# A graph attention kernel: the order of loads, casts and gathers in its head changed

### Which function is being tuned?

```python
h, q, k, v = (node_features @ W + b for W, b in ((Wn, bn), (Wq, bq), (Wk, bk), (Wv, bv)))
eh = edge_features @ We + be
attn_in = concatenate([q[src], k[tgt], eh], axis=-1)
hmid = leaky_relu(attn_in @ A1 + b1, 0.2)
scores = leaky_relu(hmid @ A2 + b2, 0.2)
w = softmax(scores.mean(axis=-1), axis=0)
out = segment_sum(w[:, None] * v[tgt], src, num_segments=num_nodes)
y = h + out
y = gamma * (y - mean(y)) / sqrt(var(y) + 1e-5) + beta
result = layernorm(x + y)
```

### What does the change do?

The sync engine loads the edges and targets of pairs 0 and 1 behind chunks 9 and 13 of the table, and the source indices of the next two turns behind chunks 16 and 18, instead of behind the table. The wait for the node weights and the store of bn_row that follows it move from ScalarE to the sync engine. GpSimd issues the gathers of the first 8 groups before it makes its constants. VectorE copies the folded weights without waiting for the index pattern, whose cast moves behind the table.

```diff
+AHEAD = 9, 13
+AHEAD_SRC = 16, 18
+EARLY_FIRST = 8
...
# sync engine
             for c in range(chunks):
                 table_step(c)
+                if c in AHEAD:
+                    pair_step(AHEAD.index(c), AHEAD.index(c), 0)
+                if c in AHEAD_SRC:
+                    src_load(1 + AHEAD_SRC.index(c), 1 + AHEAD_SRC.index(c))
             for c in range(chunks - XA, chunks):
                 products_out(c)
-            for m in range(1, SRC_RING):
-                src_load(m, m)
             sp.dma_start(wv_sb[:, :], wv).then_inc(s_late, 16)
             sp.dma_start(wn_sb[:, :], wn).then_inc(s_late, 16)
             for t, b in ((bv_row, bv), (bn_row, bn), (gamma_row, gamma), (beta_row, beta)):
                 row_of(sp, t, b, s_late)
+            sp.wait_ge(s_late, 16 * NODE_WEIGHTS)
+            sp.dma_start(y_dram[n_pad:n_pad + P, :], bn_row[:, :]).then_inc(s_y_init, 16)
...
             def turn(i, w, nodes):
                 for u in range(TURN_PAIRS):
-                    pair_step(u + TURN_PAIRS * i, u % 2, u // 2 + TURN_PAIRS // 2 * i)
+                    if not isinstance(i, int) or u + TURN_PAIRS * i >= len(AHEAD):
+                        pair_step(u + TURN_PAIRS * i, u % 2, u // 2 + TURN_PAIRS // 2 * i)
...
# GpSimd
+            def early(r):
+                if r > 1:
+                    pool.wait_ge(s_table, min(chunks, chunks * (r - 1) // (RING - 2)))
+                for k in range(TILES):
+                    at = r * TILES + k
+                    gather(rows[:, r, k, :], x_rows, src_i[:, 0, at:at + 1], s_rows[r])
+
+            pool.wait_ge(s_src[0], 16)
+            for r in range(EARLY_FIRST):
+                early(r)
+
             pool.iota(iota_i[:, :], [[P, P]], base=0, channel_multiplier=1).then_inc(s_iota, 1)
...
-            pool.wait_ge(s_src[0], 16)
-            for r in range(RING):
-                if r > 1:
-                    pool.wait_ge(s_table, min(chunks, chunks * (r - 1) // (RING - 2)))
-                for k in range(TILES):
-                    at = r * TILES + k
-                    gather(rows[:, r, k, :], x_rows, src_i[:, 0, at:at + 1], s_rows[r])
+            for r in range(EARLY_FIRST, RING):
+                early(r)
...
# ScalarE
             act.wait_ge(s_bias_col, 1)
-            act.wait_ge(s_late, 16 * NODE_WEIGHTS)
-            act.dma_start(y_dram[n_pad:n_pad + P, :], bn_row[:, :]).then_inc(s_y_init, 16)
...
# VectorE
             dve.memset(we_in[:, 1, 0:DE], 0.0).then_inc(s_cast, 1)
-            dve.wait_ge(s_iota, 2)
-            dve.tensor_copy(iota_f[:, :], iota_i[:, :]).then_inc(s_cast, 1)
-            dve.memset(cols[:, 12:13], EPS).then_inc(s_cast, 1)
             dve.memset(zeros_f, 0.0).then_inc(s_zeros, 1)
             dve.wait_ge(s_fold, 1)
...
             low(chunks - 1)
 
+            dve.wait_ge(s_iota, 2)
+            dve.tensor_copy(iota_f[:, :], iota_i[:, :]).then_inc(s_cast, 1)
+            dve.memset(cols[:, 12:13], EPS).then_inc(s_cast, 1)
             dve.memset(pk[:, blocks:blocks + EXTRA, :, :], 0.0).then_inc(s_cast, 1)
+            dve.wait_ge(s_cast, 3)
```

More of the change, by code:

```diff
@@ L407, in pair_step @@
                     s_edge[slot], 16)
+            for c in range(chunks):
+                table_step(c)
+                if c in AHEAD:
+                    pair_step(AHEAD.index(c), AHEAD.index(c), 0)
+                if c in AHEAD_SRC:
+                    src_load(1 + AHEAD_SRC.index(c), 1 + AHEAD_SRC.index(c))
+            for c in range(chunks - XA, chunks):
+                products_out(c)
+            sp.dma_start(wv_sb[:, :], wv).then_inc(s_late, 16)
+            sp.dma_start(wn_sb[:, :], wn).then_inc(s_late, 16)
+            for t, b in ((bv_row, bv), (bn_row, bn), (gamma_row, gamma), (beta_row, beta)):
+                row_of(sp, t, b, s_late)
+            sp.wait_ge(s_late, 16 * NODE_WEIGHTS)
+            sp.dma_start(y_dram[n_pad:n_pad + P, :], bn_row[:, :]).then_inc(s_y_init, 16)
             def node_step(i, u):
@@ L480, in _, with gather @@
         def _(pool):
+            def gather(to, source, at, s):
+                pool.indirect_dma_start(to, None, source, bass.IndirectOffsetOnAxis(at, 0)).then_inc(s, 16)
+            def early(r):
[7 more added lines that the diff above has]
+                early(r)
             pool.iota(iota_i[:, :], [[P, P]], base=0, channel_multiplier=1).then_inc(s_iota, 1)
@@ L493, in _ @@
             pool.memset(flag[:, :], 0.0).then_inc(s_const, 1)
-            def gather(to, source, at, s):
-                pool.indirect_dma_start(to, None, source, bass.IndirectOffsetOnAxis(at, 0)).then_inc(s, 16)
-            pool.wait_ge(s_src[0], 16)
-            for r in range(RING):
-                if r > 1:
-                    pool.wait_ge(s_table, min(chunks, chunks * (r - 1) // (RING - 2)))
-                for k in range(TILES):
-                    at = r * TILES + k
-                    gather(rows[:, r, k, :], x_rows, src_i[:, 0, at:at + 1], s_rows[r])
+            for r in range(EARLY_FIRST, RING):
+                early(r)
             def turn(i, w, later, of=RING):
```

### What did one profiled run look like?

How to read it: one execution, slowest core, us unless ns; L and a number is a source line. 1 busy time by engine, 2 the same in 40 slices (tenths; PEclk the granted TensorE clock), 3 DMA queues, 4 the chain that set the end, 5 groups by cost and what they waited for, 6 DMA issues and landing times.

```text
span 4957.9 us, 57577 instructions
## 1 busy us (share of the span) xinstructions
PE 3231.7 (65%) x10245; PEld 1589.6 (32%) x10448; DVE 1423.9 (29%) x3449; ACT 754.0 (15%) x1309; POOL 3061.0 (62%) x3245
## 2 busy tenths in 40 slices
PE   5766666667666667666666666666666666666666
PEld 4333333333333333333333333333333333333333
DVE  4233333333333333333332222222222222222223
ACT  3211111111111111111111111111111111111112
POOL 5666666666666666666666666666666666666662
PEclk8888878887888888778878787788787778777777
DMA  6333333333333333333333333333333323333332
GB/s 172 93 102 96 100 98 98 100 97 100 97 102 98 96 98 99 101 97 98 100 100 91 89 89 87 88 90 89 87 90 89 89 87 91 87 88 90 87 87 54
DMA packets 304958, 469.85 MB, mean 95 GB/s; under 512 B 80801, under 2 KB 146465, under 8 KB 304498
## 3 DMA queue, kind: packets, MB, share of 16 engines
q1 hardware_dynamic: 199938, 254.94, 17.3%
q0 software_dynamic: 103328, 211.82, 15.9%
q10 hardware_dynamic: 1360, 0.20, 0.0%
HBM read 446.81 MB, written 19.86 MB: 94 GB/s over the span
## 4 chain that ended last, share of the span: by engine, by line
another core or an unknown queue 42%; PE 24%; issue 21%; ACT 5%; DVE 4%; DVEq 2%; DMA 0%; ACTq 0%; SPq 0%; POOL 0%; POOLq 0%
PE banks L698 7%; PE banks L741 6%; PE banks L750 4%; PE banks L713 4%; ACT sloped L618 3%; DVE hidden L954 3%; ACT head_s L606 1%; PE banks L706 1%; PE banks L761 1%; DVEq L324 1%; DVE onehot L937 0%; PE banks L664 0%; DVEq L937 0%; DVEq L94 0%
## 5 line engine op out<-in xcount | busy, mean ns | idle before, releaser
L496 POOL DMA_INDIRECT rows<-pq_dram,src_i x3160 | 2986.8, 945 | 1776.0 <-issue 890.1
L698 PE MATMUL banks<-hidden,a_wide 128*128 128x512 f32 x1612 | 1096.3, 769 | 1095.5 <-DVE hidden L954 1030.0
L954 DVE SCALAR_TENSOR_TENSOR hidden<-banks,bias_col,sloped 128x512 f32<-128x512 f32 x806 | 604.3, 750 | 2733.6 <-ACT sloped L618 2120.1
L618 ACT ACTIVATE sloped<-banks,bias_col 128x512 f32<-128x512 f32 x806 | 540.2, 686 | 3907.3 <-remote 2417.3
L741 PE MATMUL banks<-edge,w_fold 128*128 128x512 f32 x1612 | 1011.0, 715 | 12.5 <-DMA edge<-in_edges_dram 10.7
L750 PE MATMUL banks<-onehot,pk 128*128 128x512 bf16 x2216 | 705.5, 423 | 325.5 <-issue 171.3
L698 PEld LDWEIGHTS banks<-hidden,a_wide 128*128 128x128 f32 x1612 | 300.0, 232 | 1184.2 <-DVE hidden L954 1059.3
L713 PE MATMUL banks<-ident,rows 128*128 128x128 f32 x3160 | 534.0, 296 | 106.1 <-issue 105.7
L750 PEld LDWEIGHTS banks<-onehot,pk 128*128 x2418 | 262.6, 109 | 1051.5 <-issue 981.1
L713 PEld LDWEIGHTS banks<-ident,rows 128*128 128x128 f32 x3160 | 432.3, 155 | 312.7 <-issue 207.4
L741 PEld LDWEIGHTS banks<-edge,w_fold 128*128 128x128 f32 x1612 | 349.9, 236 | 335.0 <-issue 323.9
(11 more groups left out here) (138 smaller groups left out, 696.2 us busy)
## 6 DMA issues: line engine op xcount, KB each, us to landing
dst_b<-in_dst_pairs_dram SPq DMA_DIRECT2D x403, 256.0 KB
edge<-in_edges_dram SPq DMA_DIRECT2D x403, 256.0 KB
rows<-pq_dram,src_i POOLq DMA_INDIRECT x3160
xa<-in_x_chunks_dram SPq DMA_DIRECT2D x25, 256.0 KB
pq_dram<-hidden SPq DMA_DIRECT2D x25, 256.0 KB
node_x<-in_x_blocks_dram SPq DMA_DIRECT2D x100, 64.0 KB
node_r<-in_x_rows_dram SPq DMA_DIRECT2D x100, 64.0 KB
y_dram<-node_y SPq DMA_DIRECT2D x100, 64.0 KB
```

The costliest lines, as they stand in the source:

```text
L496: pool.indirect_dma_start(to, None, source, bass.IndirectOffsetOnAxis(at, 0)).then_inc(s, 16)
L618: act.activation(sloped[:, h, :], pre[2 * slot + h], ACT.Identity, bias=bias_col[:, 1:2], scale=SLOPE).then_inc(s_sloped, 1)
L698: pe.matmul(heads[slot], a2_wide[:, j, :], hidden[:, j, :], start=(j == 0), stop=(j == QUAD - 1 or last), skip_group_check=True).then_inc( ...
L954: dve.scalar_tensor_tensor(out=hidden[:, j, :], in0=pre[j], scalar=bias_col[:, 0:1], in1=sloped[:, h, :], op0=ALU.add, op1=ALU.max).then_i ...
```

### How long did it take before?

| what | value |
|---|---|
| median of 3 runs | 4963.56 us (4963.33 to 4964.34) |
| profiled execution | 4960.03 us, span 4957.9 us |
| TensorE matmul | 3231.7 us (65% of the span) |
| TensorE weight load | 1589.6 us (32%) |
| VectorE | 1423.9 us (29%) |
| ScalarE | 754.0 us (15%) |
| GpSimd | 3061.0 us (62%) |
| gathers of pq_dram, x3160 | 2986.8 us busy, 945 ns each |
| moved in all | 469.85 MB, mean 95 GB/s (first of 40 slices: 172) |

### What happened to the run time?

Run time stayed within half a per cent, down by 0.2%.

The kernel with the change took 4955.91 us (median of 18 runs; before, in the same sessions, 4966.56 us). The ratio is 0.998 with an interval of 0.9973 to 0.9986: some 9.9 us less, between 7.0 and 13.4 us. One of the 18 runs of the kernel after took 14201.92 us and is left out of the ratio. The profiled execution took 4955.34 us, with a span of 4953.4 us.

The account below looks back on a forecast made before the run. The pair loop, with gathers in bursts and waits between, was taken to bound most of the span. Savings of 5 us (start) and 10 us (joint), less 3 us for loads: 4963.6 - 12 = 4951.5 us, range 4943 to 4964.

Parts of the forecast that it names:

- The 10 us at the joint between table and pairs: Behind the table: first edge product at about 105.5 us instead of 115.67 us, some 10 us saved.
- hidden stall: Behind the table: part of a stall hidden by the wait for edges may show again; none taken off in likeliest case.
- The 5 us at the start: At the head: the table's first matmul at about 6.3 us instead of 11.26 us, some 5 us saved.
- The price of the loads, put at 3 us: During the table: 1 MB more moved, priced at 2 to 3 us (6 us if nothing hid it); 3 us taken off.
- The loop passes the shift on: Pair loop: its pace stays, and a gain at the head is passed on to the end as a shift.
- The feared longer bursts: Pair loop: some 265 gather bursts each grow 0.1 us, losing 26 us, about 4975 us; slower by over 0.2%: chance 0.12.

### Why was the prediction right in its total and wrong in two terms?

**The main cause.** The change made the kernel 9.9 us faster (ratio 0.998, 0.9973 to 0.9986) because the edges of the first pairs were already there when the table ended and ScalarE's first copy no longer stood behind the node weights. The loads and the moved wait for the weights alone, put into the kernel before, gave 4960.60 us beside 4969.02 us, a ratio of 0.9979 (0.9970 to 0.9988). Taking either gate back cost: with the edges loaded behind the table again the kernel was at 0.9996 (0.9987 to 1.0005), with a wait of 10.34 us for them in the trace; with the wait for the weights back on ScalarE at 0.9991 (0.9982 to 1.0000), with its first copy 7.59 us behind the first rows that TensorE turns after the table, instead of 1.18 us.

**The 10 us at the joint between table and pairs: right.** The prediction had the first edge product start some 10 us earlier, as nothing but the wait for the edges and ScalarE's copy stood behind the turned rows. From the turned rows to the edge product it took 11.75 us before and 0.88 us after; as the table ended 2.79 us later in the trace after, the product itself started 8.08 us earlier (107.59 against 115.67 us). No hidden stall came out behind it, as the prediction had it: from the edge product to the first gather of the pair loop it took 5.97 us before and 4.50 us after.

**The 5 us at the start: wrong, they didn't reach the end.** The prediction took it that a table that starts 5 us earlier ends 5 us earlier. The table did start 4.83 us earlier, and in the profiled execution ended 2.79 us later. With nothing but the index cast moved and the first gathers issued ahead of GpSimd's constants the kernel took 4970.63 us beside 4969.02 us (ratio 1.0003, 0.9994 to 1.0012), so 5 us less lies outside the interval. In that kernel's trace the lead was still 5.48 us at the 21st of the 25 casts that ScalarE makes, one a chunk, and one wait of 11.00 us ahead of the 22nd turned it into a delay of 5.63 us. Such waits belong to the gathers that GpSimd issues beside the table: with no gather until the table was done, the 25 casts took 55.3 us instead of 91.8 us, and the longest wait ahead of a cast was 2.4 us. With the whole change the lead went earlier, at the loads of pair 1: TensorE waited 5.15 us for x there, and 3.74 us of lead at the 14th cast were 1.99 us of delay at the 15th. That the lead is lost at such places in every execution is argued from these traces, each of a single execution, and from the timing of the start alone. From the 22nd cast on, the end of the table is nearly fixed: 14.92 to 15.48 us to the turned rows in all six kernels with gathers beside the table.

**The price of the loads, put at 3 us: undersized, and not to be seen at the end.** In a table without gathers the 1 MB cost 7.2 us (casts of 62.5 us instead of 55.3 us, one execution each). In the real table it shows as a wait of TensorE of 4.14 to 5.15 us behind the loads of pair 1 in the three kernels that load edges in it, where the other three wait 1.8 us at most. At the table's end it can't be read apart: in single profiles the table ended (turned rows) at 103.92, 107.93 and 109.63 us in three kernels that load no edges in it, and at 104.44, 106.71 and 107.98 us in three that do. With the loads and the moved wait alone, 11.03 us less stood between the turned rows and the first gather of the loop than before (6.69 against 17.72 us), and the timing gained 10.4 us (6.0 to 14.9 us): by that the loads cost some 5 us at the end at most.

**The loop passes the shift on: right, as far as single executions show.** From the first gather of the pair loop to the end, eight profiles took 4834.0 to 4849.3 us, with that gather anywhere between 112.09 and 155.63 us. The change brought it forward by 9.55 us; that this is so close to the 9.9 us of the timing is in part chance, as the two profiled spans differ by only 4.5 us. The feared longer bursts didn't come: between 1000 and 2000 us, GpSimd's waits in the gathers, those put down to "issue" aside, came to 191.4 us before and 190.5 us after.

**So the total was near by luck in part (12 us forecast, 9.9 us measured), with two terms off in opposite directions:** the 5 us of the start that weren't to be had, and the 3 us for the loads that the end didn't show. In absolute time some 3 us of the miss (4951.5 us forecast, 4955.91 us measured) are the kernel before itself, 4963.56 us in three runs and 4966.56 us in the runs beside the change. The prediction's way to a slower kernel, bursts of gathers that each grow by 0.1 us, was added up loosely: 26 us on 4951.5 us are 4977.5 us, not 4975 us.

### What carries over to other kernels?

An earlier start of a stage is worth something only if the waits inside the stage belong to the stage itself: where another stream (here GpSimd's gathers) sets when they end, the lead can be lost in one of them. Where two waits end close together at a joint, price them together, as each holds the path when the other is taken away. And in a kernel that one stream paces, look for the first step of that stream (here the first gather of the loop, 121.64 against 112.09 us) and follow what releases it.

### What was not expected of the hardware?

The gathers beside the table lengthened it by 27 to 37 us: ScalarE's 25 casts took 82.2 us in the kernel before (15.05 to 97.22 us) and 91.8 us with the earlier start, but 55.3 us with the gathers held back. The long waits end at about the moment when GpSimd can go on after a run of gathers: in the kernel with the start alone the last gather of a run went out at 90.41 us, ScalarE's cast came at 94.57 us and the next gather at 94.90 us, though the matmul that releases the cast is recorded at 77.45 us. By the program, ScalarE and GpSimd wait there on the same counter, which TensorE raises once a chunk: ScalarE for 22 chunks, GpSimd for 23, and the matmuls of the 23rd are recorded from 83.19 us.

The bytes of the gathers are a rival: 64 gathers of 64 KB are four times the 1 MB of the loads, so at 7.2 us for that they would cost some 29 us (an estimate). But then the time should stand at the loads of x, and TensorE's waits for these between 15 and 90 us were no longer with the gathers beside the table than with the gathers held back:

```profile
PE banks L671 <- DMA xa<-in_x_chunks_dram: 5.3, 4, 1.5
```

```profile
PE banks L671 <- DMA xa<-in_x_chunks_dram: 7.0, 11, 1.6
```

What in the chip links the gathers and the late release was not tried.

Two rules of the Trainium skill, on the page "Perfetto Trace Analysis", bear on these rows. Its section "DMA Instruction — SWDGE (GPSIMD)" says that the recorded end of such a DMA is that of writing its descriptors, not of moving the data; the trace agrees, since with the gathers held back the fourth gather's bar ended at 73.12 us (72.18 + 0.94) and the rows were there for TensorE at 75.48 us. Its section "Summary: the profiler window per engine type" says that the end recorded for TensorE is an estimate, with the actual end hidden. That bears on the matmul recorded at 77.45 us, and no run here shows when it truly ended; but the next chunk's matmul is recorded from 83.19 us on the same engine, 11.38 us before the cast, so a late end alone hardly explains the wait.
